# Eight scatters of a tile's slot numbers, issued one by one between later evictions

## The edit

In the turns of batches 1 to 14 only the first of a tile's eight scatters is still issued once its slot numbers are there. The 2nd and 3rd wait for VectorE's 8th and 9th eviction of the batch, before GpSimd's addition to R2; the 4th to 8th follow that addition and wait for evictions 11 to 15. Batch 15 issues its eight (of tile 14) at once, as before.

```diff
+        SCATTER_JOBS = (0, 8, 9, 11, 12, 13, 14, 15)
...
+            def scatter_piece(k):
+
+                nc.gpsimd.indirect_dma_start(
+                    out=table[0], out_offset=bass.IndirectOffsetOnAxis(ap=st8[:, 0, k:k + 1], axis=0),
+                    in_=stt[:, 0:1], in_offset=None).then_inc(S0.scat_a, 16)
+
+            def scatters_behind(b, first, n):
+
+                for k in range(n):
+                    wait_apart(pool, dve_evac, JOBS_BEFORE + DVE_JOBS * b + SCATTER_JOBS[first + k])
+                    scatter_piece(first + k)
+
             def scatter_tile(r):
...
-                for k in range(L0E.K):
-                    nc.gpsimd.indirect_dma_start(
-                        out=table[0], out_offset=bass.IndirectOffsetOnAxis(ap=st8[:, 0, k:k + 1], axis=0),
-                        in_=stt[:, 0:1], in_offset=None).then_inc(S0.scat_a, 16)
+                scatter_piece(0)
...
                 if not first:
                     scatter_tile(b - 1)
+                    if last:
+                        for k in range(1, L0E.K):
+                            scatter_piece(k)
+                    else:
+                        scatters_behind(b, 1, 2)
                 wait_apart(pool, dve_evac, JOBS_BEFORE + DVE_JOBS * b + R2_JOB - 2 * last)
                 chain(nc.gpsimd.tensor_tensor(R2b[:], R2[:], rows[:, 2, :], ALU.add))
                 nc.gpsimd.tensor_tensor(R2b[:], R2b[:], X[:, bass.ds(b, 1), :].rearrange("t o d -> t (o d)"),
                                         ALU.add).then_inc(r2b_ready, 1)
+                if not first and not last:
+                    scatters_behind(b, 3, 5)
                 if not first:
                     wait_apart(pool, S0.scat_a, 16 * L0E.K * b)
```

## The program it belongs to

```python
x = x + xcond0(layernorm(x), cond, ctx)      # self-attention, attention to ctx (375 keys), GLU
x = x + ffn0(layernorm(x))                   # 64 experts, each token goes to 8 of them
x = x + xcond1(ctx, layernorm(x), cond, cond)
x = x + ffn1(layernorm(x))                   # 8 experts, each token goes to 1 of them

def xcond0(x, t, context):
    x = mha(adaln1(x), adaln1(x)) + x        # 16 heads of 64
    x = mha(adaln2(x), context) + x
    return glu_ff(adaln3(x)) + x

def ffn0(h):
    affinity = sigmoid(h @ router_w)
    top_scores, top_idx = top_k(affinity, 8)
    ...
```

## The kernel as it stood

| | |
|---|---|
| time, median of 3 runs | 2996.72 us (2996.38 to 2997.3) |
| the profiled execution's own time | 2986.88 us |
| its span | 2985.1 us |
| busy share of the span | PE 93%, PEld 64%, DVE 51%, ACT 37%, POOL 30% |
| mean granted clock of TensorE | 0.967 |
| scatters of line 635 | 120 of 954 ns, from 175.9 to 1426.1 us |
| chain that ended last, by releaser | PE 33%, another core or an unknown queue 3%, DVE 1% |
| GpSimd's wait for the next tile's statistics (line 286) | 366.6 us in 15 waits, longest 24.5 |

### One profiled run, no edit

One profiled execution on the slowest core, in us unless ns is written; L12 is line 12 of the kernel. 1 busy time (PEld: TensorE's weight loads), 2 busy tenths in 40 slices (PEclk: granted clock), 3 DMA queues, 4 the chain that ended last, 5 costly groups with the idle time before them and its releaser, 6 DMA issues. The chain is left out here.

```text
span 2985.1 us, 61655 instructions
## 1 busy us (share of the span) xinstructions
PE 2767.5 (93%) x18151; PEld 1904.4 (64%) x18152; DVE 1517.6 (51%) x4453; ACT 1091.5 (37%) x2869; POOL 890.4 (30%) x1692
## 2 busy tenths in 40 slices
PE   7999999999999999999789997999999999999698
PEld 5766666666666676667545554565666566656597
DVE  4445554444554444555455554565556555654432
ACT  1433333333333333333245552343334333433332
POOL 1012211212221211220244442644444444441243
PEclk9999999999999999999889998999999999999899
DMA  6000000000000000000357763100110010000251
GB/s 220 9 7 8 8 8 8 3 5 8 8 8 8 3 5 8 8 8 4 125 172 221 221 173 115 39 21 21 32 30 21 21 32 30 21 21 7 83 172 28
DMA packets 87764, 145.65 MB, mean 49 GB/s; under 512 B 22402, under 2 KB 64383, under 8 KB 86160
## 3 DMA queue, kind: packets, MB, share of 16 engines
q1 hardware_dynamic: 44304, 84.85, 9.1%
q0 software_dynamic: 20848, 41.09, 5.1%
q10 hardware_dynamic: 22544, 18.89, 1.9%
HBM read 116.17 MB, written 29.51 MB: 49 GB/s over the span
## 5 line engine op out<-in xcount | busy, mean ns | idle before, releaser
L976 PE MATMUL psG<-W,ctxT 128*125 128x512 f32 (+2 forms) x896 | 408.6, 599 | 5.2 <-DVE v L2610 5.2
L970 PE MATMUL psG<-ctxT,W 128*128 128x375 f32 (+1 forms) x1024 | 388.0, 527 | 8.1 <-issue 7.1
L970 PEld LDWEIGHTS psG<-ctxT,W 128*128 128x128 f32 x1024 | 189.9, 190 | 168.2 <-issue 115.5
L964 PEld LDWEIGHTS psG<-hT,W 128*128 128x128 f32 x2304 | 277.9, 200 | 18.4 <-ACT hT L1632 16.1
L1601 ACT ACTIVATE probs<-psG,nmax 112x375 f32<-112x375 f32 (+1 forms) x384 | 233.2, 619 | 146.1 <-DVE nmax L2015 146.0
L964 PE MATMUL psG<-hT,W 128*128 128x112 f32 x2304 | 281.7, 283 | 3.2 <-ACT hT L1632 3.2
L931 PE MATMUL psO<-probsT,v 125*64 125x112 f32 (+2 forms) x3584 | 219.7, 273 | 67.3 <-ACT probsT L1607 49.8
L976 PEld LDWEIGHTS psG<-W,ctxT 128*125 128x125 f32 (+2 forms) x896 | 159.5, 186 | 179.0 <-issue 170.9
L931 PEld LDWEIGHTS psO<-probsT,v 125*64 125x64 f32 (+2 forms) x3584 | 184.2, 143 | 139.2 <-issue 76.6
L2015 DVE TENSOR_REDUCE nmax<-psG 112x1 f32<-112x375 f32 (+1 forms) x384 | 208.6, 599 | 47.3 <-PE psG L907 47.3
L907 PE MATMUL psG<-kT,qT 64*112 64x375 f32 (+1 forms) x768 | 178.4, 545 | 9.2 <-ACT v L1858 7.4
(11 more groups left out here) (391 smaller groups left out, 4775.4 us busy)
## 6 DMA issues: line engine op xcount, KB each, us to landing
W<-in_ew SPq DMA_DIRECT2D x64, 384.0 KB
expert_rows<-W ACTq DMA_DIRECT2D x144, 128.0 KB
W<-in_ew SPq DMA_DIRECT2D x8, 2048.0 KB
ctxT<-in_ctxT SPq DMA_DIRECT2D x16, 375.0 KB, 3.2
kT<-in_ctx SPq DMA_DIRECT2D x16, 375.0 KB
normed_rows<-hrow SPq DMA_DIRECT2D x32, 112.0 KB, 1.9
W<-normed_rows,ids POOLq DMA_INDIRECT x144
slot_table<-stt,st POOLq DMA_INDIRECT x136, 4.8
```

What stands on the lines that cost most here:

```text
L964: mm = nc.tensor.matmul(bank[:, j * T:(j + 1) * T], wt[:, c, n0 + j * P:n0 + (j + 1) * P], hT[:, c, :], start=(c == 0), stop=(c == DC - 1))
L970: mm = nc.tensor.matmul(bank[:, 0:n], wt[:, c, n0 + j * P:n0 + (j + 1) * P], src[:, c, 0:n], start=(c == 0), stop=(c == DC - 1))
L976: mm = nc.tensor.matmul(bank[0:kn, 0:512], src[:, c, k0:k0 + kn], wt[:, c, n0 + half * 512:n0 + (half + 1) * 512], start=(c == 0), stop=(c ...
```

## Forecast, written ahead of the run

TensorE was taken to set the first stage's pace, waiting for late PSUM copies. Fourteen batches giving back 6.28 us make 88 us; less some 10 us for lone scatters, 2996.7 - 78 = 2918 us, range 2900 to 2965.

## Measured

The edit saved 3.7% of the run time.

The kernel takes 2888.05 us after the change (2887.2 to 2891.29), against 2997.01 us before on the same chip: 109 us less, a ratio of 0.9633 with a 95% interval of 0.9619 to 0.9647. The profiled execution after took 2887.68 us (span 2885.9); that of before, an earlier one, took 2986.88.

The account below looks back on a forecast made before the run.

Parts of the forecast that it names:

- the stall at 6.28 us a batch: End of attention to the context: turns to transposes 11.01 us, less batch 0's 4.73; over batches 1 to 14, 88 us.
- some 10 us for what lone scatters hold up: Taken off the first-stage gain for the spread scatters: 0.7 us a batch, leaving 78 us.
- The stall sits at the end of the attention: End of attention to the context: VectorE has 27 nameless waits, 87.1 us in all, so nearly every batch stalls.
- A run of scatters holds back TensorE's signals: First stage: back-to-back scatters hold back TensorE's signals to the copying engines; one scatter alone holds them back little.
- The sum: Whole kernel: 2996.7 - 78 = 2918 us, the 78 being 88 us of stall less some 10 us.
- the end of the measured stretch: The stall was measured from TensorE's last turns at 709.66 to the transposes of line 855 at 720.67: 11.01 us.
- The way to the other side: New places: each of seven scatters delays a signal about 1 us, losing 7 us a batch; 3007 us, chance of slower 0.05.

## Afterwards

### Why the gain was larger than forecast

The main cause: GpSimd issued eight indirect DMA writes back to back in each batch, 1.25 us apart, and while they ran, and for up to 1.7 us after, VectorE and ScalarE got TensorE's signals late, so TensorE, which waits for their copies, stood still. With pauses between the scatters a batch of the first stage takes 81.44 us and not 88.68; 14 x 7.24 = 101 us of the measured 109 are read from the traces in this way. That it is the unbroken row of scatters and not the place was shown twice: eight at the old place in pairs with a pause of 1.9 us take 81.45 us a batch and 2886.68 us in all, and seven in a row moved into the GLU bring back a stall, 85.29 us a batch and 2943.77 us. That it is not the amount written was shown by eight scatters of 16 rows in place of 112: 89.78 us a batch, 3009.97 us.

The forecast had this cause and the direction. What failed were two terms of its sum: it priced the stall at 6.28 us a batch, which measured 7.24, and it took off some 10 us for what lone scatters hold up, which measured nothing.

Point by point, the prediction said:

- The stall sits at the end of the attention, where the eight run, in nearly every batch. Right: the waits of VectorE's copies there whose releaser the trace can't name fell from 87.1 us to 4.1, and what is left is that of batch 15, which keeps its eight together.
- A run of scatters holds back TensorE's signals, and one alone holds them back little. Right for the row; lone ones cost nothing that the period shows, as the fourth point tells.
- The stall costs 11.01 - 4.73 = 6.28 us a batch. This term was too small. It is the time from the last turns of the exponentials to the transposes behind them, in a batch with scatters less one without, and it took everything after these transposes as unchanged. But the granted clock was 0.50 (1.2 GHz) from 718 to 722 us, after TensorE had been busy for 1.39 of the 4 us from 714. The transposes took 1.75 us against 0.98 after the change, and the 48 matmuls behind them 5.86 against 5.52. From the turns to the copy of queries behind these transposes, VectorE's next, the kernel before takes 7.33 us longer in this batch; the mean of 14 batches is 7.24, so the term missed 14 x 0.96 = 13 us.
- Some 10 us were taken off for what lone scatters still hold up. This term was wrong: with no scatters at all in these batches the period is 81.45 us, with the eight spread it is 81.44. There is nothing to take off.
- The sum started from the timed 2996.7 us, but its stall came from a trace whose execution took 2986.88 us. The timed difference is 109 us and the traces show 101; the 8 us between were not seen in any trace. That the stalls of the timed executions are longer is likely, but was only argued: the traced execution was 10 us shorter than the median of the timed ones, and in the one trace the batches vary from 87.1 to 89.2 us.

So 13 + 10 + 8 = 31 us, and 2918 - 31 = 2887. The deduction and the end of the measured stretch were choices of the forecast. These two alone, 23 us, take 2918 to 2895 us, under the lower bound of 2900.

- The way to the other side, that each scatter delays a signal wherever it stands, at 1 us apiece, is refuted by the same two periods: 81.44 us with the eight spread (the last two of them 1.24 us apart) and 81.45 with none.

What holds the signals back inside the chip stays open. That signals come late is read from the code and the trace of before. The held copies wait in the code for nothing but the count that TensorE's turns raise. The trace has these turns ended by 711.4 us, and TensorE went on to the 16 matmuls behind them, yet only VectorE's first copy began before 716 us, at 714.57. The rest of that stretch, in the timeline of before:

```profile
711.21 1.95 PE L964 MATMUL psG<-hT,W 128*128 128x112 f32 x16
...
716.00 0.45 ACT L1607 ACTIVATE probsT<-psT 125x336 f32<-125x336 f32 x1 [5.25 <-remote]
...
716.50 1.39 PE L931 MATMUL psO<-probsT,v 125*64 125x112 f32 x12 [3.34 <-ACT probsT L1607]
717.43 0.51 DVE L2027 COPY probsT<-psG 125x336 f32<-125x336 f32 x1 [2.35 <-remote]
...
718.85 0.45 ACT L1607 ACTIVATE probsT<-psG 125x336 f32<-125x336 f32 x1 [2.40 <-remote]
```

The four copies start 1.43, 1.43 and 1.42 us apart, so the signals came one after another. The scatters' packets do not pile up in their DMA queue: the trace of before has 32 of them in each stretch of some 1.25 us, the last before 718.6. And TensorE itself is touched: with four or seven scatters in a row, and with eight of 16 rows, it halts for 0.3 to 1.5 us in the middle of a block of matmuls on nothing that the trace shows. Nor do the runs separate the pause from the number under way: pairs that wait for their landing have at most two scatters under way at a time.

The Trainium skill, SBUF — State Buffer, section "Who interferes with whom", says that only the SBUF port pair shared by VectorE and GpSimd causes contention, in which TensorE and ScalarE have no part, and that a DMA never contends with a compute engine. This trace does not fit it: VectorE ran nothing from 709.88 to 714.57 us, TensorE and ScalarE were held too, and the row of GpSimd's DMAs cost a batch 7.24 us. The measurement decides. The Trainium skill, DMA: Bandwidth & Descriptors, section "Why a DMA increments its semaphore by 16 and not by 1", says that a DMA generated by GpSimd has all 16 engines post their increment, whatever its shape. That would fit a cost that does not depend on the rows; no run here isolates it.

### What to carry to other kernels

Where GpSimd issues several indirect DMAs in a row beside a busy TensorE, look at the waits of the engines that copy from PSUM: a wait with a nameless releaser that falls into the row, or ends within some 2.5 us behind it, may be the row's doing, though GpSimd itself is far from the critical path. TensorE pays for as much of it as it has no other work for. A pause after every second one, by waiting for its landing, was enough here (81.45 us a batch); it needs no other engine's progress to hang on. And when a stall is sized from a trace, follow the two timelines until their distance no longer changes, as the lower clock behind the stall belongs to its price (0.96 us of 7.24 here).

### What the runs showed of the hardware

- Four indirect writes from GpSimd 1.25 us apart held VectorE for 3.39 us and eight of them for 4.69 and then 2.35 us; pairs with a pause of 1.9 us held nothing that a batch's time shows (81.45 us, against 81.45 without scatters).
- The hold does not shrink with the rows: 8.94 us with 16 rows each, at 1.15 us from one to the next. Neither do the packets: 256 for eight scatters, with 16 rows as with 112.
- A lone indirect write of 112 rows landed 1.9 us after its issue of 0.94 us ended, by the wait of the next one for it.
- A hold costs less than it lasts while TensorE has other work at hand: 3.39 us of it, beside 16 matmuls, cost a batch 0.80 us.
